# An attention and mixture-of-experts layer on one core: a plan with other weights, and TensorE's filler products taken out

### What is the reference?

```python
x = layernorm(hidden)
x = x + global_latent_attn(rmsnorm(x, norm1_w), ...)   # causal, all earlier keys
x = x + local_gqa_attn(rmsnorm(x, norm2_w), ...)       # 0 <= i - j < 32
x = hidden + layernorm(x)
h = layernorm(x) * ln_gamma + ln_beta
shared_out = silu(h @ sw1.T) @ sw2.T
gate = one_hot(argmax(probs)) * top_prob               # probs = softmax(h @ router_w.T)
routed_out = sum over experts e of gate[e] * (silu(h @ ew1[e].T) @ ew2[e].T)
out = x + layernorm(shared_out + routed_out)
```

### Which lines change?

The fillers go: the function that counts them in the plan, the one that issues them, and their knobs. The plan is drawn up with other estimates for eight kinds of step, an earlier start of the weights' preparation (`feed`) and lower weights for the chains `close` and `norms`. No function that computes a step is changed.

```diff
-    "fxa": [(DVE, 1.8), (POOL, 2.6)], "fh": [(DVE, 1.275)], "fhT": [(PE, 0.3), (ACT_E, 0.45)],
+    "fxa": [(DVE, 1.8), (POOL, 2.6)], "fh": [(DVE, 1.58)], "fhT": [(PE, 0.257), (ACT_E, 0.675)],
...
-    "fohT": [(PE, 0.223), (DVE, 1.031)], "fmask": [(PE, 0.647), (DVE, 2.0)], "fw1s": [(PE, 0.539), (DVE, 0.641)],
-    "fw1": [(PE, 2.986)], "fz": [(DVE, 0.672)], "fact": [(ACT_E, 1.229)], "fh1": [(DVE, 3.219)], "fw2": [(PE, 6.15)],
-    "fsel": [(DVE, 2.303)], "fw2s": [(PE, 0.614)], "fsum": [(DVE, 1.16), (POOL, 1.058)], "fout": [(DVE, 1.296)],
+    "fohT": [(PE, 0.223), (DVE, 1.031)], "fmask": [(PE, 0.647), (DVE, 2.0)], "fw1s": [(PE, 0.624), (DVE, 0.998)],
+    "fw1": [(PE, 3.404)], "fz": [(DVE, 0.614)], "fact": [(ACT_E, 1.229)], "fh1": [(DVE, 3.219)], "fw2": [(PE, 5.916)],
+    "fsel": [(DVE, 2.299)], "fw2s": [(PE, 0.614)], "fsum": [(DVE, 1.218), (POOL, 1.433)], "fout": [(DVE, 0.884)],
 }
...
-KNOBS = {
-    "idle": 1.372, "share": 0.406, "most": 23, "fronts": 2, "feed": 33.972, "warm": 0.15, "from": 40.0,
-}
+KNOBS = {"fronts": 2, "feed": 30.371}
...
-    "pv": -0.5, "close": 0.896, "local": 0.9, "attend": 0.931, "norms": 1.515, "feed": 0.0, "front": 0.5, "qk": 0.0,
+    "pv": -0.5, "close": 0.66, "local": 0.9, "attend": 0.931, "norms": 1.43, "feed": 0.0, "front": 0.5, "qk": 0.0,
...
-    def fillers(s, ready):
-
-        if not (s[0] == "qk" or s[0] in TAKES) or free[PE] < KNOBS["from"]:
-            return 0
...
-        idle = t - free[PE]
-        return min(KNOBS["most"], int(idle * KNOBS["share"] / KNOBS["warm"])) if idle > KNOBS["idle"] else 0
...
-        n = fillers(s, ready)
-        if n:
-            plan.append(("warm", n, *s))
...
-            def warm(n, *s):
-
-                if s[0] == "qk":
-                    m = UNIT[s[1:]]
-                    if m >= 2:
-                        pe.wait_ge(exp_done, m - 1)
-                    room = scores[m % 2][:, 0:QB]
-                else:
-                    take(pe, s)
-                    room = bank(s)[:, 0:QB]
-                for _ in range(n):
-                    pe.matmul(room, identb[:], identb[:].unsqueeze(1).broadcast_to([P, 2, P]), start=True, stop=True)
```

More of the change, by code:

```diff
@@ L1055, in _ @@
             run = {"weights": weights, "wturn": wturn, "scales": scales, "xT": xT_turn, "proj": proj, "kT": k_turn, "qT": q_turn,
-                   "warm": warm, "qk": qk_product, "pv": pv_product, "oT": o_turn, "onT": on_turn, "wo": wo_product, "fhT": fhT,
+                   "qk": qk_product, "pv": pv_product, "oT": o_turn, "onT": on_turn, "wo": wo_product, "fhT": fhT,
                    "frouter": frouter, "fohT": fohT, "fmask": fmask, "fw1s": fw1s, "fw1": fw1, "fw2": fw2,
```

### What did one profiled run look like?

The page is one execution under the profiler, slowest core; times in us unless marked ns, Lnnn a source line. Parts: engine busy times, 40 slices in busy tenths (PEclk is TensorE's granted clock), DMA queues, the critical chain, the costliest instruction groups (busy, mean ns, idle before and its releaser), DMA issues.

```text
span 719.8 us, 16247 instructions
## 1 busy us (share of the span) xinstructions
PE 576.0 (80%) x6019; PEld 292.9 (41%) x6019; DVE 405.5 (56%) x1054; ACT 355.3 (49%) x490; POOL 234.2 (33%) x624
## 2 busy tenths in 40 slices
PE   2238549968897998989989899888999989947774
PEld 1105235424453442644354353344345433533562
DVE  2654956565475666656665655555536552465275
ACT  1022316854744579448845666565686658301210
POOL 3624782285165237221641112311015120032100
PEclk9999779998999999999999999989999999987897
DMA  8000000000000000000000000000000000000000
GB/s 229 1 1 0 1 2 2 2 1 1 2 2 2 1 10 1 2 1 10 1 2 2 8 3 1 10 1 1 6 5 2 2 9 1 2 0 5 5 0 8
DMA packets 8811, 6.20 MB, mean 9 GB/s; under 512 B 1944, under 2 KB 8096, under 8 KB 8736
## 3 DMA queue, kind: packets, MB, share of 16 engines
q1 hardware_dynamic: 5312, 2.52, 1.3%
q10 hardware_dynamic: 3424, 2.64, 1.3%
HBM read 4.11 MB, written 1.05 MB: 7 GB/s over the span
## 4 chain that ended last, share of the span: by engine, by line
PE 50%; DVE 22%; POOL 13%; issue 8%; ACT 4%; DVEq 0%; SPq 0%; DMA 0%; POOLq 0%; ACTq 0%
PE osum_g L920 14%; PE scores L894 10%; PE misc L1041 5%; PE misc L1030 4%; ACT prob L753 3%; PE scores L888 3%; PE misc L938 3%; PE misc L920 3%; DVE early L1352 2%; PE misc L969 2%; PE misc L870 1%; DVE qT L1246 1%; DVE early L1393 1%; PE misc L861 1%; PE misc L958 1%
## 5 line engine op out<-in xcount | busy, mean ns | idle before, releaser
L753 ACT ACTIVATE prob<-scores 128x1024 f32<-128x1024 f32 (+3 forms) x352 | 307.6, 932 | 191.9 <-PE scores L894 189.0
L920 PE MATMUL osum_g<-prob,V 128*32 128x256 f32 (+1 forms) x2304 | 175.1, 393 | 12.0 <-ACT oTs_g L762 4.8
L894 PE MATMUL scores<-qT,kT 64*128 64x512 bf16 (+3 forms) x760 | 130.1, 363 | 26.1 <-ACT prob L753 12.9
L894 PEld LDWEIGHTS scores<-qT,kT 64*128 64x128 bf16 x760 | 34.9, 94 | 135.7 <-issue 121.7
L693 POOL TENSOR_SCALAR_AFFINE_SELECT prob<-prob 128x512 f32<-128x512 f32 x64 | 41.8, 674 | 142.8 <-ACT prob L753 142.5
L920 PEld LDWEIGHTS osum_g<-prob,V 128*32 128x32 f32 x2304 | 52.9, 111 | 76.2 <-issue 57.3
L938 PE MATMUL misc<-identb 128*128 128x256 bf16 x254 | 40.9, 318 | 24.2 <-DVE kT L1235 9.1
L710 POOL TENSOR_SCALAR frs<-fmv 128x1 f32<-128x1 f32 x16 | 3.4, 210 | 157.3 <-DVE fmv L1409 157.2
L1041 PE MATMUL misc<-t2T,h1p 128*128 128x512 bf16 x192 | 47.3, 398 | 4.4 <-DVE h1p L1386 4.4
L1030 PE MATMUL misc<-early,t1T 128*128 128x256 bf16 x384 | 44.0, 273 | 0.7 <-DVE kT L1235 0.7
L1393 DVE TENSOR_TENSOR early<-misc,oh 128x512 f32<-128x512 f32 x32 | 22.0, 687 | 35.8 <-PE misc L1041 34.6
(11 more groups left out here) (214 smaller groups left out, 807.1 us busy)
## 6 DMA issues: line engine op xcount, KB each, us to landing
X<-in_L_attn_hidden_dram SPq DMA_DIRECT2D x8, 128.0 KB, 4.6
early<-in_L_ffn_expert_w_dram ACTq DMA_DIRECT2D x1, 1024.0 KB, 7.3
out_dram<-X SPq DMA_DIRECT2D x16, 64.0 KB, 1.5
rope<-in_rope_dram SPq DMA_DIRECT2D x1, 256.0 KB, 3.6
early<-in_L_ffn_shared_w_dram ACTq DMA_DIRECT2D x2, 128.0 KB, 8.2
wraw_l<-in_L_attn_l_wq_dram ACTq DMA_DIRECT2D x1, 64.0 KB, 2.6
ident<-in_ident_dram SPq DMA_DIRECT2D x1, 64.0 KB, 2.5
wraw_g<-in_L_attn_g_wq_dram SPq DMA_DIRECT2D x1, 64.0 KB
```

Of the source, the lines that this page charges most:

```text
L753: act.activation(prob[:, n % NP, :, lo:hi], src, ACT.Exp, scale=float(HD) ** -0.5).then_inc(exp_done, 1)
L894: ins = pe.matmul(o[:, :, c:c + w], kT[a][rows, g, P * (t % kept[a]):P * (t % kept[a]) + P], qT[a][rows, b % Q_KEPT[a], 2 * g:2 * g + 2, q ...
L920: ins = pe.matmul(o[32 * m:32 * m + 32, q:q + w], V[a][:, t % kept[a], g, :], prob[:, n % NP, j, c:c + w], start=(first and k == 0), stop= ...
```

### What were the times without the change?

| stretch (us) | PE busy, us | of that fillers (L938), us (count) | granted PE clock |
|---|---|---|---|
| 40 to 80 | 26.86 | 6.14 (39) | 0.96 |
| 80 to 120 | 24.38 | 5.81 (28) | 0.79 |
| 120 to 160 | 32.31 | 0.61 (4) | 1.00 |
| 320 to 360 | 38.01 | 0.00 (0) | 1.00 |
| 440 to 480 | 34.45 | 0.00 (0) | 0.89 |
| 600 to 640 | 34.05 | 4.78 (36) | 0.96 |
| 640 to 680 | 25.58 | 9.43 (56) | 0.82 |
| 680 to 720 | 25.95 | 9.64 (61) | 0.80 |
| whole span | 576.04 | 43.39 (270) | 0.936 |

### What happened to the run time?

The kernel now needs 1.3% less time.

The changed kernel takes 709.93 us as the median of four runs (705.76 to 710.96), against 718.38 us before; the ratio, which goes by all runs and not by the two medians, is 0.9867 with a 95% interval of 0.9822 to 0.9912. By the medians that is 8.5 us faster, where 5 us were forecast, inside the stated range. The profiled execution took 709.0 us; its span is 707.3 us. The lines of the kernel moved up by about 20 to 33: the products of the second expert layer, L1041 before, are L1008, those of the first, L1030 before, are L997.

A forecast was written before the change was run, and what follows sets the result against it. TensorE bounds the middle, a chain through VectorE, GpSimd and TensorE the start and tail. Gains of 16 + 2 less 13 us for the clock net about 5 us: 713 us, range 701 to 729.

The forecast's parts named there:

- The mechanism: Start and tail: fillers issue only when the next product's bank or operand is released, so a run delays what follows.
- The credit: Time removed from the chain, which spends 3% of 719.8 us, about 21 us, in filler products.
- 16 + 2 us: Filler removal gains about 16 us at start and tail, perhaps 2 us more between 120 and 600 us.
- three runs in full: Filler runs at 103, 646 and 683 us, credited 11.7 us; of the other 9 us, half was credited.
- The loss by the clock: Start and tail: without fillers TensorE restarts cold more often, 0.9 to 1.7 us each, 13 us in all.
- ten more cold restarts: Some six more in the tail and four at the start, at 1.3 us each.
- The order: New weights reorder the middle; no row prices that, so the range was widened by some 8 us.
- The strongest way to the other side: Clock stays low at both ends, stretching roughly 60 us of products: 26 us lost against 18, about 726 us; slower 0.33.

The follow-up runs named there:

- two mixtures of them: No fillers, planner weights switched after step 892 of 1261: old order then new 708.92 us (ratio 0.9865), new order then old 710.57 us (ratio 0.9912).

### Why was the prediction right, and where its sum was off?

**The main cause.** In the old order of steps, runs of filler products that began only after TensorE's wait was over delayed the real product behind them, and that delay is gone. With the old order and all fillers taken out, the kernel ran 6.4 us faster than before (ratio 0.9900, 0.9863 to 0.9936); with only eight of the 31 runs of fillers taken out, those that began straight after a wait and that the real step followed at once, 5.9 us faster (0.9918, 0.9888 to 0.9947); with only these eight kept, it was as slow as before (1.0016, 0.9986 to 1.0046). The whole change gave 8.5 us (0.9867, 0.9822 to 0.9912). The new order alone, with the fillers kept, gave about as much, 8.1 us (0.9882, 0.9844 to 0.9920); that it does so by putting fewer fillers in the way is read from its trace and not shown.

**The mechanism was named.** The prediction said that fillers wait for the same bank as the next product and therefore delay it. That held. A filler run that waits for the very release that the real step needs cannot fill that wait: before, TensorE idled 9.10 us for a VectorE copy, and only then ran 23 fillers for 5.09 us.

**The credit was too large.** The prediction credited the removal with 16 + 2 us, among them three runs in full: 5.1 us at 103 us, 3.8 at 646 and 2.8 at 683. The step that failed was to take the full length of these runs off the chain. By the starts of the same VectorE instructions in the profiled runs of the old order with and without fillers, taking them out gained 2.3, 2.8 and 0.45 us, 5.5 of the 11.7. Two things come off: the products behind a run go slower without it, and another input may be nearly as late. Without the 5.09 us run at 103 us, TensorE next waited for GpSimd's keys until 104.68 us and then ran its next two groups in 1.06 and 1.89 us where they had taken 0.86 and 1.07. Without the run at 683 us, VectorE's own steps ruled instead.

At the last residual the old order without fillers was ahead by 10.8 us in all (674.23 against 663.45). Of these, 1.6 us are not explained: the lead grows from 3.0 to 4.6 us between 460 and 480 us although no filler run lies there. The clock granted from 470 to 480 us was 0.71 before, 0.66 with the eight runs taken out and 0.66 in the new order with fillers; it was 0.90 in the changed kernel and 1.00 in the old order without any fillers or with only the eight. That points at fillers other than the eight; it was not tried. The 9.2 us between the profiled runs and the 6.4 us between the medians do not conflict: the profiled run of before, 721.58 us, is 3.6 us above its median of 717.98 us, the other, 712.36 us, 0.7 above its own.

**The loss by the clock was sized far too high.** The prediction subtracted 13 us for ten more cold restarts. The clock did fall: 0.96 to 0.59 between 40 and 80 us in the changed kernel, 0.64 in the old order without fillers. Yet at 68.5 us the latter stood level with before (68.58 against 68.44): there the chain goes through GpSimd and VectorE, and slow products fit into TensorE's idle time. The slower products that can be found on the chain of the old order without fillers cost about 5 us, an estimate: 1.5 us of the lead lost between 104.7 and 125.8 us, 0.5 us at 616 (1.23 against 0.73), 0.7 at 639 (4.49 against 3.78), and in the last part 1.9 (24 products of the first expert layer 4.38 against 2.63, twelve of the second 4.61 against 4.46). The last part as a whole, from the last residual to the last output scaling, took 42.98 us with fillers and 44.55 without, a net loss of 1.6 us; it took 42.16 us where the fillers of that part but one run were kept. The step that failed was to price each cold restart at the full 1.3 us whether or not its product was on the path.

One page would have made the same mistake larger. The Trainium skill, "TensorE: Matmul & The Clock Gate", in its Terms, prices throttled time at that time multiplied by the share of the clock that is missing. By that rule, as an estimate, the 44 us of additional half-clock time in the changed kernel (2 x 0.064 x 719.8 = 92 us before, 2 x 0.096 x 707.3 = 136 us after) would cost 22 us; about 5 us can be found on the chain of the old order without fillers, whose clock was 0.902, and the changed kernel became 8.5 us faster, so this trace does not agree where TensorE is waiting anyway.

**Two errors met.** A loss too high by about 8 us (13 against 5) and a credit too high by about 4 (18 against 14, which is the 9.2 us between the profiled runs and the 5 us lost) gave a net of 5 us, near the measured 6.4 us for the fillers alone. The forecast of the direction was earned by the mechanism; the closeness of the number was not.

**The order was left unpriced.** The prediction widened its range for the new weights and gave them no gain. With the new order and the fillers kept, the kernel took 709.84 us, 8.1 us less than before, and with the fillers out as well 709.93 us. So the gains do not add up. The new order moves block 6's feed-forward part: the run of 17 fillers that had held its second expert layer for 3.81 us is now one of 4, for 1.03 us, while 23 fillers at 620 us lie beside a wait of GpSimd's that lasts to 634 us. Its chain holds 11.5 us of fillers against 22.3 before. This reading is incomplete: if 22.3 us of fillers cost the old order 6.4 us, these 11.5 should still cost the new one about 3 (an estimate); the profiled runs differ by 2.5 us (711.46 against 709.0), the medians not at all. That the new order gains by something else while fillers are there is a rival that no run excludes. Without any fillers, the old order took 711.62 us, the new one 709.93 us, and two mixtures of them 708.92 and 710.57 us, with intervals against before that overlap. So the medians put the order by itself at about 3 us or less; its sign, and its share in the last 2 us of the result, stay open.

**The strongest way to the other side did not happen, though part of its condition did.** It had the clock at its lower level through most of both ends, at a price of 26 us. The granted clock was 0.59 between 40 and 80 us, which is mostly the lower level, and 0.74 to 0.80 in the other three stretches at the ends. The price that can be found on the chain was about 5 us. Two of its inputs were also misread from the table of before: the clock at the ends was not about 0.8 throughout but 0.96 between 40 and 80 us, and the real products there come to 72 us, not 60.

### What carries over to other kernels?

A filler that needs the same semaphore as the step behind it runs after the wait, not in it, and delays that step: here eight such runs, 14.9 us long, cost 5.9 us. Leave it out; whether fillers with storage of their own, issued before the wait, would gain was not run here. Price a slower clock only for products that the chain of waits goes through: between 40 and 80 us it fell from 0.96 to 0.64, and the chain, ruled there by other engines, lost nothing by 68.5 us. When a change has two parts that can be separated, do not add their gains: here 6.4 and 8.1 us made 8.5.

### What did the hardware show that was not expected?

Between 40 and 80 us the granted clock of TensorE fell from 0.96 to 0.64 (its upper level 2.4 GHz, its lower 1.2 GHz) when the fillers of the old order were taken out, and the first block's global residual started at 68.44 us instead of 68.58. Fillers of a late run also pay the lower clock themselves: 23 of the same shape took 5.09 us at 103 us (granted clock 0.50) and 2.67 us at 674 us (1.00), where they followed real products, so that a run meant to warm the engine costs the most exactly where the engine is cold. Nor did the length of a wait alone tell the clock behind it: after the same 22 fillers at full clock, twelve products ran at 0.62 behind a wait of 2.97 us in one kernel and eleven recorded ones at 1.00 behind 3.19 us in another.
